# Where the row maxima of the next attention group are made: one core turn for all of a group, in place of halves of two

**Trace summary.** One profiled execution on the slowest core, in us unless ns is written; L12 is line 12 of the kernel. 1 busy time (PEld: TensorE's weight loads), 2 busy tenths in 40 slices (PEclk: granted clock), 3 DMA queues, 4 the chain that ended last, 5 costly groups with the idle time before them and its releaser, 6 DMA issues. The chain is left out here.

```text
span 1265.3 us, 21731 instructions
## 1 busy us (share of the span) xinstructions
PE 1235.9 (98%) x8132; PEld 866.6 (68%) x8132; DVE 799.4 (63%) x1529; ACT 603.3 (48%) x938; POOL 381.9 (30%) x557
## 2 busy tenths in 40 slices
PE   9999999999999998999999999999988999999998
PEld 7988888888888865444444444444434998888997
DVE  6655565655555489888888888888842444444441
ACT  6455352625254230666666666766665223332222
POOL 3243342524241420223222222222222233322223
PEclk9999999999999998999999999999999999999999
DMA  8021110202020475656666455564021121111100
GB/s 300 1 83 38 47 63 22 75 9 84 5 80 17 103 156 75 107 101 95 98 100 110 85 87 87 88 103 75 22 60 43 51 53 34 42 41 38 49 17 17
DMA packets 85888, 87.41 MB, mean 69 GB/s; under 512 B 16396, under 2 KB 68620, under 8 KB 85516
## 3 DMA queue, kind: packets, MB, share of 16 engines
q1 hardware_dynamic: 85592, 86.01, 31.7%
q10 hardware_dynamic: 192, 0.02, 0.0%
HBM read 51.75 MB, written 33.84 MB: 68 GB/s over the span
## 5 line engine op out<-in xcount | busy, mean ns | idle before, releaser
L1425 DVE TENSOR_REDUCE part_mx<-bank 128x1 f32<-128x512 f32 (+2 forms) x576 | 364.2, 685 | 60.7 <-PE bank L1712 58.4
L1180 ACT ACTIVATE PT<-big 128x1024 f32<-128x1024 f32 (+3 forms) x384 | 298.2, 810 | 184.5 <-PE big L1731 183.9
L584 ACT ACTIVATE silu<-big 128x512 f32<-128x512 f32 x128 | 76.8, 600 | 276.9 <-PE big L526 259.1
L1712 PE MATMUL bank<-K,Q 96*128 96x128 bf16 (+2 forms) x1280 | 200.2, 265 | 2.4 <-DVE part_mx L1425 2.4
L1000 POOL TENSOR_SCALAR_AFFINE_SELECT PT<-PT 128x256 f32<-128x256 f32 x256 | 104.0, 409 | 312.2 <-ACT PT L1180 308.9
L1731 PE MATMUL big<-Q,K 99*128 99x512 bf16 (+3 forms) x768 | 189.0, 330 | 5.5 <-ACT PT L1180 3.8
L1712 PEld LDWEIGHTS bank<-K,Q 96*128 96x128 bf16 x1280 | 101.8, 98 | 113.4 <-DVE part_mx L1425 56.5
L1746 PE MATMUL bank<-PT,Vg 128*32 128x512 f32 (+3 forms) x1536 | 164.5, 500 | 1.8 <-ACT PT L1180 1.3
L548 PE MATMUL bank<-wd_h,gT_h 128*128 128x256 f32 x512 | 147.6, 288 | 5.4 <-POOL gT_l L671 5.4
L548 PE MATMUL bank<-wd_h,gT_l 128*128 128x256 f32 x512 | 144.5, 282 | 0.0
L548 PE MATMUL bank<-wd_l,gT_h 128*128 128x256 f32 x512 | 144.3, 282 | 0.0
(11 more groups left out here) (219 smaller groups left out, 2000.4 us busy)
## 6 DMA issues: line engine op xcount, KB each, us to landing
Q<-q_parts SPq DMA_DIRECT2D x192, 64.0 KB, 4.9
K<-k_parts SPq DMA_DIRECT2D x96, 128.0 KB, 5.2
v_groups<-va SPq DMA_DIRECT2D x32, 256.0 KB, 2.5
Vg<-v_groups SPq DMA_DIRECT2D x16, 512.0 KB, 7.9
o_groups<-Osb SPq DMA_DIRECT2D x32, 256.0 KB, 2.5
o_in<-o_groups SPq DMA_DIRECT2D x128, 32.0 KB, 1.8
o_in<-o_sums SPq DMA_DIRECT2D x128, 32.0 KB, 1.8
out<-X SPq DMA_DIRECT2D x8, 512.0 KB, 2.9
```

What stands on the lines that cost most here:

```text
L584: act.activation(silu[:, j % 2, :], half(j % 2), ACT.Silu).then_inc(f.silu_done.sem, 1)
L1180: act.activation(PT[:, h0:h0 + 2, 0:w], st[:, :, 0:w], ACT.Exp, scale=SCALE).then_inc(p_done.sem, 1)
L1425: dve.tensor_reduce(part_mx[:, g % 2, col:col + (nh - 1) * CT + 1:CT, slot], s, AX.X, ALU.max).then_inc(ring_free.sem, 1)
L1712: last = pe.matmul(s[:, j * nk * P:(j + 1) * nk * P], Q[g][0:PARTS, qt // CT, h0 + j, qt % CT * P:(qt % CT + 1) * P], K[g][0:PARTS, h0 + j ...
```

**Old kernel.**

| what | value |
|---|---|
| time, median of 3 | 1265.41 us (1264.92 to 1268.54) |
| the profiled execution, time | 1267.05 us |
| its span | 1265.3 us |
| TensorE (PE) busy | 1235.9 us, 98% |
| VectorE (DVE) busy | 799.4 us, 63% |
| ScalarE (ACT) busy | 603.3 us, 48% |
| GpSimd (POOL) busy | 381.9 us, 30% |
| reductions to row maxima (L1425) | 576, 364.2 us busy |

**Reference program.**

```python
def _local_causal_attention(q, k, v):
    ...
    scores = jnp.einsum('bhqd,bhkd->bhqk', qh, kh) * hd ** (-0.5)
    causal = jnp.tril(jnp.ones((S, S), dtype=bool))
    scores = jnp.where(causal, scores, jnp.float32(-1000000000.0))
    attn = jax.nn.softmax(scores, axis=-1)
    out = jnp.einsum('bhqk,bhkd->bhqd', attn, vh)
    ...
local_out = _local_causal_attention(q, k, v)
out = g * mem_out + (1.0 - g) * local_out
...
x = x + 0.5 * _L0_ffn_ref(_layernorm(x), ...)
x = x + _L0_attn_ref(_layernorm(x), ...)
x = x + 0.5 * _L0_ffn_ref(_layernorm(x), ...)
```

**Patch.**

`timeline` no longer takes `next2`: the first walk of a turn is all 36 units of the next group. The transpose of its first half comes after 13 units, that of its second half three steps of the second walk after the last unit, or when fewer are left, behind them. The last two units are held back while more than eight steps of the second walk are left. `_START` ends with group 0, so ten units less stand in front of the core; the last turn but one gets all 36. ScalarE gets waits for the stores of the Q, K and V parts ahead of its first exp.

```diff
-MAX0 = 3
 LEAD = 100
 KEEP = 2
+BEHIND = 8
+LAST_ROWS = 3
 ...
-def timeline(next1, next2):
+def timeline(next1):
 ...
-    walk1 = [(1, u) for u in range(NU0, NU)] * next1 + [(2, u) for u in range(NU0)] * next2
+    walk1 = [(1, u) for u in range(NU)] * next1
     walk2 = []
     for i in range(1, NQ + next1):
         walk2 += [("scores2", i, 0), ("scores2", i, 1), ("pv", i - 1)]
-        if i == MAX0 and next1:
-            walk2.append(("maxrows", 1, 0))
 ...
-            elif units < RING:
-                ready = 1e9
-        early = walk2 and next2 and (dealt * width > all1 * (walked + LEAD)
-                                     or len(walk2) > 1 and len(walk1) - units <= KEEP)
+        early = walk2 and (dealt * width > all1 * (walked + LEAD)
+                                     or len(walk2) > BEHIND and len(walk1) - units <= KEEP)
 ...
-            if units == min(NU - NU0 + RING, len(walk1)):
-                walk2.insert(0, ("maxrows", 1, 1))
+            if units == NU0 + RING:
+                walk2.insert(0, ("maxrows", 1, 0))
+            if units == NU:
+                walk2.insert(LAST_ROWS, ("maxrows", 1, 1))
 ...
-    return numbered([timeline(not last or g + 1 < GROUPS, not last or g + 2 < GROUPS) for g in range(GROUPS)], 0)
+    return numbered([timeline(not last or g + 1 < GROUPS) for g in range(GROUPS)], 0)
 ...
 _START = ([("scores1", 0, u) for u in range(NU0 + RING)] + [("maxrows", 0, 0)]
-          + [("scores1", 0, u) for u in range(NU0 + RING, NU)] + [("scores1", 1, u) for u in range(RING)]
-          + [("maxrows", 0, 1)] + [("scores1", 1, u) for u in range(RING, NU0)])
+          + [("scores1", 0, u) for u in range(NU0 + RING, NU)] + [("maxrows", 0, 1)])
 ...
             act.wait_ge(am_done.sem, am_done.after(2 * B * BT - 1))
+            for t in part_out:
+                act.wait_ge(t.sem, t.after(2 * CHUNKS - 1))
+            for t in va_out:
+                act.wait_ge(t.sem, t.after(CHUNKS - 1))
```

**After the run.** New time over old: 1.0233, so slower.

The changed kernel takes 1296.32 us (median of 4, 1292.57 to 1297.89) beside 1265.76 us for the kernel before: a ratio of 1.0233, with a 95% interval from 1.0205 to 1.0261. It is slower by some 30 us. The profiled execution is the shortest of the four, 1292.57 us with a span of 1290.8 us and a mean granted clock of 0.994; the other three had 0.990 to 0.991. The profiled execution of the kernel before took 1267.05 us, so the two profiles differ by 25.5 us and the two medians by 30.6: some 5 us of the difference lie in no profile.

A forecast was written before the change was run, and what follows sets the result against it. It took TensorE to bound the core and VectorE the stretch just in front. Terms: 1265.4 - 4.8 + 1 + 3 - 1 = 1263.6 us, put at 1262.8 for TensorE's slack, between 1256.5 and 1268.0.

The forecast's parts named there:

- the wait at each group's end: At each turn's end: a multiplication by V covers most of the last transpose's 1.13 us wait; 0.2 us for 15 groups, 3 us.
- slack of TensorE: In the sum: part of the two added terms may hide in TensorE's slack, so 1262.8 us instead of 1263.6.
- The other side: At each group's end: VectorE falls behind, full 1.13 us wait in 15 groups (17 us), half recovered, 1270 us; slower had 0.18.
- TensorE as the bound: In the core, 600 to 700 us: TensorE bounds the time, busy for all of 100 us, VectorE for 85.63.
- The front: Before the core: with ten units gone it starts at about 496.6 to 497 us, saving 4.5 to 5 us, all on the path.
- The last group but one: There the ten units return, at most 4 us of TensorE time; taken as 1 us because that group has waits and is thin.
- The clock: Between 500 and 520 us: the granted clock of 0.77 may recover with the earlier core; 1 us counted of at most 4.

**Why the prediction was wrong.**

**The main cause.** The change puts the transpose of a group's second half of maxima directly behind the last unit that it depends on. TensorE then stands still for 1.13 us at the end of every turn, and a group takes 1.8 us more: 23.9 us over thirteen groups. That it is the place and not the dealing of the units is shown from both sides. With only that transpose put close in the kernel before, which kept ten units in lead, the time rose from 1268.4 to 1294.1 us. With one order of units and the transpose none, three or four steps behind its unit, the changed kernel took 1300.4, 1278.8 and 1271.7 us, beside 1267.6, 1268.4 and 1267.6 for the kernel before.

**The step that failed** is the size of the wait at each group's end. The prediction had a multiplication by V of 1.06 us between the last unit and its transpose, to cover the wait, and took 0.2 us for each of 15 groups, 3 us. The multiplication stands in front of the last unit, not behind it, so it covers nothing and the full 1.13 us remains in each of the 15: in one turn the multiplication starts at 713.96 us, the last unit at 714.96 and the transpose at 716.48. The diff holds this: the transpose goes in three steps behind, but only if three steps are left. The units are spread over the width that the second walk has done, and the last of the 36 comes behind the last step. The prediction read the place of the insert and did not follow the dealing to its end. It then took 0.8 us off its sum for slack of TensorE, which its own row, busy for 100 us of 100, did not show.

**The other side was named, and priced too low.** The prediction gave, as its strongest way to a slower time, the full wait in all 15 groups, 17 us, half of it recovered. Nothing was recovered; more was lost than the wait. The period rose by 1.8 us for a listed wait of 1.13 us, and in the kernel before, with the transpose put close, by 1.67 us for one of 1.50 us. Behind the transpose VectorE has waited too, 0.51 us. About 0.3 us of the period went when the transpose in the middle of the turn was moved two steps back; the time of that run stayed at 1296.4 us, as its last group took 5.6 us more, at a granted clock of 0.83 where the changed kernel had 1.00. The rest of the difference, some 0.4 us a group, is not traced to a single wait.

**TensorE as the bound** was read from 100 busy us of 100. It held in so far as a wait of TensorE came back in the period in full. It was too simple to tell how much more would be lost: TensorE and VectorE (85.6 us of 100) pass work to and fro, and once a transpose tied them together both had gaps. The Trainium skill, Perfetto Trace Analysis, section Identifying the Most-Contended Engine, says that matmul busy time is no good measure of how near TensorE is to its limit, and points to the busy share of weight loads instead. The trace shows the two apart: between 600 and 700 us before, weight loads are busy 43.6 us of 100 where matmuls are busy 100. How near TensorE was to its limit no run here measured.

**In order.** Between the last unit and the transpose no matmul starts, although the next scores, which start 0.11 us after the transpose, do not depend on it: they belong to the first half of the queries, and ScalarE had read the scores before them by 715.19 us, 1.3 us before the transpose at 716.48. The Trainium skill, PSUM — Partial Sum Buffer, section Engine vs sequencer instructions, says that matmuls start and complete in program order while a weight load may overlap them. By that rule the trace agrees: 1.13 us without a matmul.

**The front** was predicted as 4.5 to 5 us saved. The core does start 4.2 us earlier, so that step held up to its first matmul. All of it on the path was too much: ScalarE issues the three transfers of the maxima first, the exp starts only 2.5 us earlier, and 1.9 us are left when the second group starts.

**The last group but one** was taken at 1 us for its ten more units, and took 1.3 us more than before; the term was near. The last group, for which nothing was forecast, took 2.0 us more. Most of that is not its own: counted from a group's first scores, its stretch takes in the last units of the turn before and their transpose with the wait. Counted from the second scores, behind the transpose, the last group but one took 1.6 us more and the last 0.3. **The clock** was counted as 1 us. TensorE is granted half its full 2.4 GHz between 500 and 505 us in both kernels, and the mean from 495 to 510 us rose from 0.54 to 0.66, which is 1.8 us of clock; but between 460 and 470 us it fell from 1.00 to 0.83, 1.7 us. So nothing was won in sum.

With the transpose four steps behind its unit the wait is gone, and the kernel is still 0.3% above the one before, 1271.7 against 1267.6 us. A part is in the groups, 28.7 to 29.3 us against 28.56. About half goes with TensorE's clock: executions of the two with the same mean granted clock differ by 1.7 us in the mean (1269.1 and 1269.8 against 1267.1 to 1268.6 at 0.993), but this kernel was more often granted less, down to 0.989 where the one before had 0.991 at the least. Why was not tried, nor whether another dealing of the units would turn it.

**What to carry to other kernels.**

Where one engine's list holds a step that needs what another engine makes from the step before, the loss is set by the distance between the two in that list: here the time went from 1300.4 us with no step between to 1278.8 with three and 1271.7 with four. When a change moves such a step, write out the list to its end, above all where an insert is cut off by the end of the list, and look at what really stands between producer and consumer. A wait of 1.1 us in each of fifteen turns costs more than an earlier start of 4.2 us gives. And before a few us between two variants are put down to the edit, compare executions with the same mean granted clock: with the transpose four steps behind its unit they spread from 1267.4 us at 0.996 to 1275.3 at 0.989.

**What the runs showed of the hardware.**

A short mutual wait cost more than its length: 1.13 us listed, 1.8 us in the period; the other engine stood idle beside it, 0.58 us before its reduction and 0.51 us behind the transpose. Some executions lose clock at the end of the core: with the transpose four steps behind its unit TensorE was busy for 2.23 us between 955 and 960 us, at 0.84, and was granted 0.50 in the 5 us behind that, where the kernel before had 1.00 from 900 to 1000 us. And the earlier start of the core did not keep TensorE's clock up. Windows of 5 us, before and then after, in the columns of the windows above; the granted clock is the third number from the end.

```profile
490.00:495.00 5.00, 2.47 (x16) 1.32 (x15) 4.89 (x10) 0.00 (x0) 0.00 (x0) 1.00 0.02 5
495.00:500.00 5.00, 4.62 (x27) 2.54 (x28) 4.90 (x11) 0.00 (x0) 0.70 (x2) 0.57 0.96 146
500.00:505.00 5.00, 4.65 (x21) 1.96 (x19) 3.18 (x6) 2.13 (x3) 0.54 (x2) 0.50 1.12 118
505.00:510.00 5.00, 5.00 (x24) 1.70 (x23) 2.39 (x4) 1.62 (x3) 1.10 (x3) 0.56 1.09 198
```

```profile
490.00:495.00 5.00, 2.75 (x14) 1.62 (x12) 4.86 (x11) 0.00 (x0) 0.00 (x0) 1.00 0.00 0
495.00:500.00 5.00, 2.46 (x9) 0.84 (x9) 2.58 (x7) 0.00 (x0) 0.69 (x2) 0.71 0.78 129
500.00:505.00 5.00, 3.63 (x19) 2.32 (x20) 1.76 (x3) 2.75 (x3) 1.22 (x3) 0.50 1.14 126
505.00:510.00 5.00, 5.00 (x38) 1.97 (x36) 2.21 (x4) 2.21 (x4) 1.22 (x3) 0.76 1.07 174
```

In both, matmuls are busy for about half of the time from 490 to 495 us, and the clock falls to 1.2 GHz (0.50) behind it. It comes back a little earlier after the change, 0.76 against 0.56 between 505 and 510 us.
